# Attention loop rebuilt: mask off TensorE, half-width values products in one run per step

### Which function is being tuned?

```python
qkv = x @ W_in + b_in
q, k, v = jnp.split(qkv.reshape(B, L, H, 3 * Dk), 3, axis=-1)
attn = jnp.einsum('bihd,bjhd->bijh', q, k) * scale
attn = attn * mask - NEG * (1.0 - mask)
attn = jax.nn.softmax(attn, axis=2)
res = jnp.einsum('bijh,bjhd->bihd', attn, v)
res = res.reshape(B, L, H * Dk) @ W_out + b_out
return res + x
```

### What does the change do?

TensorE no longer applies the mask. VectorE adds a mask tile while it takes the maxima of the 8 chunks on the diagonal, and GpSimd sets the masked probabilities of 8 blocks to zero. `weigh` takes each 128-column block of probabilities as two products of 64 columns, into two halves of the PSUM partitions, over 66 instead of 96 moving columns, reading the values in place. Step n weighs head n - 1, all in one run behind the seventh chunk of scores; the probabilities have two buffers. The maxima are transposed in two halves. High and low parts are made for queries and keys together, and SyncE instead of GpSimd issues their moves. The loops are written out. The core of the diff:

```diff
-VW = 96
-MAX_AT = 64
-MAX_END = MAX_AT + TB
+VW = 66
+MAX_AT = (64, 96)
+QT = 4
+HEADS = B * H
...
+            def mask_probs(n, diagonal):
+                for c in diagonal:
+                    block = p_t[n % 2][:, s_first[c]:s_first[c] + P]
+                    pool.wait_ge(probs_ready, n * NS + c + 1)
+                    pool.affine_select(block, block, pattern=[[1, P]], compare_op=ALU.is_ge, fill=no_share, base=0, channel_multiplier=-1).then_inc(probs_masked, 1)
...
+            def low_parts(n, c):
+                cols = slice(HALF * c, HALF * (c + 1))
+                dve.wait_ge(qk_hi_ready, n * 2 + c + 1)
+                if n and c == 0:
+                    dve.wait_ge(rows_moved[(n - 1) % B], ((n - 1) // B + 1) * 64)
+                    dve.wait_ge(scores_moved[(n - 1) % B], ((n - 1) // B + 1) * 32)
+                dve.scalar_tensor_tensor(out=qk_lo[:, cols], in0=pj[c][:], scalar=b_heads[:, n // B:n // B + 1], in1=qk_hi[:, cols], op0=ALU.add, op1=ALU.subtract).then_inc(qk_lo_ready, 1)
+            def maxima(n, first, end):
                 for m, (j, c, width) in enumerate(m_chunks[:end]):
                     if m < first:
                         continue
                     dve.wait_ge(rows_done, n * NM + m + 1)
-                    if j < 4:
-                        to = max_cols[:, MAX_AT + j:MAX_AT + j + 1]
+                    if j < QT:
+                        to = max_cols[0][:, MAX_AT[0] + j:MAX_AT[0] + j + 1]
                     else:
-                        to = max_part[:, 2 * (j - 4) + c:2 * (j - 4) + c + 1]
-                    dve.tensor_reduce(to, sm[m % 2][:, 0:width], AX.X, ALU.max, negate=True).then_inc(rows_used, 1)
-                if end < NM:
-                    return
-                dve.wait_ge(rows_used, n * NM + NM)
-                pairs = max_part[:].rearrange("p (j c) -> p j c", c=2)
-                dve.tensor_tensor(max_cols[:, MAX_AT + 4:MAX_END].unsqueeze(2), pairs[:, :, 0:1], pairs[:, :, 1:2], ALU.min).then_inc(max_ready, 1)
...
+            def max_rows(n, half):
+                at = slice(MAX_AT[half], MAX_AT[half] + QT)
+                dve.wait_ge(max_turned[half], n + 1)
+                to = query_lm[n % B][at, HALF * half:HALF * (half + 1)].rearrange("p (t q) -> p t q", q=P)
+                diagonal = ident[at, at].unsqueeze(2).broadcast_to([QT, QT, P])
+                dve.tensor_tensor(to, (pj[0], sm[0])[half][at, 0:P].unsqueeze(1).broadcast_to([QT, QT, P]), diagonal, ALU.mult).then_inc(max_row_ready[half], 1)
...
+            def vector_step(n):
+                if n + 1 < HEADS:
+                    maxima(n + 1, 0, 1)
+                if n >= 2:
+                    divide(n - 2, 1)
+                if n + 1 < HEADS:
+                    maxima(n + 1, 1, 2)
+                if n + 2 < HEADS:
+                    low_parts(n + 2, 0)
+                if n + 1 < HEADS:
+                    maxima(n + 1, 2, 3)
+                if n + 2 < HEADS:
+                    low_parts(n + 2, 1)
+                if n + 1 < HEADS:
+                    maxima(n + 1, 3, 6)
+                    max_rows(n + 1, 0)
+                    maxima(n + 1, 6, NM)
+                if n >= 1:
+                    divide(n - 1, 0)
+                if n + 1 < HEADS:
+                    max_rows(n + 1, 1)
...
-                on_diag = P * j < HALF * c + width and P * j >= HALF * c
...
-                mm = pe.matmul(to[:, 0:cols], query_hh[b][:, P * j:P * (j + 1)], key_hl[b][:, HALF * c:HALF * c + cols], start=True, stop=not on_diag)
-                if on_diag:
-                    mm = pe.matmul(to[:, width - P:width], ident_b[:], mask_b[:], start=False, stop=True)
-                mm.then_inc(rows_done, 1)
...
+                pe.matmul(sm[m % 2][:, 0:cols], query_hh[b][:, P * j:P * (j + 1)], key_hl[b][:, HALF * c:HALF * c + cols], start=True, stop=True).then_inc(rows_done, 1)
+            def turn_maxima(n, half):
+                if half == 0:
+                    pe.wait_ge(rows_used, n * NM + QT)
+                    pe.wait_ge(qk_lo_ready, min(n + 1, HEADS - 1) * 2 + 2)
+                else:
+                    pe.wait_ge(max_ready, n + 1)
+                end = MAX_AT[half] + QT
+                pe.transpose((pj[0], sm[0])[half][0:end, 0:P], max_cols[half][:], ident[:]).then_inc(max_turned[half], 1)
...
-                mm = pe.matmul(to, key_hl[b][:, keys], query_hh[b][:, queries], start=False, stop=not on_diag)
-                if on_diag:
-                    mm = pe.matmul(st[c % 2][:, before:before + P], mask_b[:], ident_b[:], start=False, stop=True)
-                mm.then_inc(scores_done, 1)
+                pe.matmul(to, key_hl[b][:, keys], query_hh[b][:, queries], start=False, stop=True).then_inc(scores_done, 1)
...
-                c = chunk_of[half, j]
-                pe.wait_ge(probs_ready, n * NS + c + 1)
-                for i in range(j + 1):
-                    c = chunk_of[half, i]
-                    at = s_first[c] + P * j - s_chunks[c][2]
-                    mm = pe.matmul(pv[half][:, VW * (j % 4):VW * (j % 4 + 1)], p_t[:, at:at + P], v_head[b][:, i, :], start=(i == 0), stop=(i == j))
-                if j % 4 == 3:
-                    mm.then_inc(pv_done[half], 1)
...
+            def weigh(n, first, end):
+                b, hd = n % B, n // B
+                pe.wait_ge(probs_masked, (n + 1) * TB)
+                if n and first == 0:
+                    pe.wait_ge(o_ready, 2 * n)
+                for j in range(first, end):
+                    half = j // QT
+                    for i in range(j + 1):
+                        c = chunk_of[half, i]
+                        at = s_first[c] + P * j - s_chunks[c][2]
+                        for rows in (0, DK):
+                            mm = pe.matmul(pv[half][rows:rows + DK, VW * (j % QT):VW * (j % QT + 1)], p_t[n % 2][:, at + rows:at + rows + DK], v_all[:, b * TB + i, hd // 2, VW * (hd % 2):VW * (hd % 2 + 1)], start=(i == 0), stop=(i == j))
+                if end == TB:
+                    mm.then_inc(pv_done, 1)
+            def tensor_step(n):
                 def rows(m):
-                    if not final:
-                        score_rows(hd + b, 1 - b, m)
-                scores(hd, b, 0)
-                scores(hd, b, 1)
+                    if n + 1 < HEADS:
+                        score_rows(n + 1, m)
+                def weighed(first, end):
+                    if n:
+                        weigh(n - 1, first, end)
+                if n + 2 < HEADS:
+                    project(n + 2, 0)
                 rows(0)
+                if n + 2 < HEADS:
+                    project(n + 2, 1)
+                scores(n, 0)
                 rows(1)
-                for j in range(3):
-                    weigh(hd, b, j)
-                    scores(hd, b, j + 2)
-                    rows(j + 2)
-                scores(hd, b, 5)
-                weigh(hd, b, 3)
+                scores(n, 1)
+                scores(n, 2)
+                rows(2)
+                scores(n, 3)
+                rows(3)
+                scores(n, 4)
+                rows(4)
+                scores(n, 5)
                 rows(5)
-                for c in range(6, NS):
-                    scores(hd, b, c)
-                    rows(c)
-                if not last:
-                    if b == 0:
-                        pe.wait_ge(w_head_split, hd * 2 + 4)
-                    project(hd + 1, b, 0)
-                weigh(hd, b, 4)
-                if not final:
-                    turn_maxima(hd + b, 1 - b)
-                if not last:
-                    project(hd + 1, b, 1)
-                for j in range(5, TB):
-                    weigh(hd, b, j)
+                scores(n, 6)
+                weighed(0, TB)
+                if n + 1 < HEADS:
+                    turn_maxima(n + 1, 0)
+                scores(n, 7)
+                rows(6)
+                scores(n, 8)
+                rows(7)
+                scores(n, 9)
+                rows(8)
+                scores(n, 10)
+                rows(9)
+                scores(n, 11)
+                rows(10)
+                rows(11)
+                if n + 1 < HEADS:
+                    turn_maxima(n + 1, 1)
```

More of the change, by code:

```diff
@@ L137, in tower @@
         arena_r = sb("arena_r", [P, 8 * L], F32R)
[L140 to L143, removed]
+        p_t = [part(4608 * i, s_first[NS]) for i in range(2)]
+        v_all = part(9216, NT, H // 2, 2 * VW)
+        mask_w = part(17664, HALF)
+        masked_rows = part(18176, HALF)
         query_hh = [arena_r[:, L * i:L * (i + 1)] for i in range(0, 2)]
@@ L149, in tower @@
         key_h1 = [arena_r[:, L * i:L * (i + 1)] for i in range(6, 8)]
[L151 to L167, removed]
+        o_t = [part(20480 + 512 * i, HALF) for i in range(2)]
+        tok_sel = part(0, B * L)
+        tok_tab = part(2048, D)
+        seen = part(2176, VOCAB, NFR, rows=slice(0, N_FFT))
```

(205 more changed lines are left out.)

131 lines of the change are left out of this document (40 added, 91 removed).

### What did one profiled run look like?

The page is one execution under the profiler, slowest core; times in us unless marked ns, Lnnn a source line. Parts: engine busy times, 40 slices in busy tenths (PEclk is TensorE's granted clock), DMA queues, the critical chain, the costliest instruction groups (busy, mean ns, idle before and its releaser), DMA issues.

```text
span 719.5 us, 13139 instructions
## 1 busy us (share of the span) xinstructions
PE 666.7 (93%) x4615; PEld 578.9 (80%) x4615; DVE 347.6 (48%) x918; ACT 298.4 (41%) x528; POOL 142.3 (20%) x189
## 2 busy tenths in 40 slices
PE   3787999999999999999997899999985999999997
PEld 2665888888888888888885788988774889899997
DVE  3645666666666666664165822212248824222222
ACT  2372454545454545443333334444311544433331
POOL 9416111111111111130001711112102200112110
PEclk9897999999999999999999899999996899999999
DMA  5140222222222223220000001021000000110010
GB/s 188 38 88 5 46 48 44 47 44 47 44 47 44 47 44 86 60 44 15 1 1 1 1 30 30 29 58 30 30 30 1 0 1 1 30 59 29 29 45 29
DMA packets 24128, 26.86 MB, mean 37 GB/s; under 512 B 5321, under 2 KB 18385, under 8 KB 24050
## 3 DMA queue, kind: packets, MB, share of 16 engines
q0 software_dynamic: 3840, 12.59, 8.5%
q1 hardware_dynamic: 20260, 13.90, 6.5%
HBM read 12.84 MB, written 1.05 MB: 19 GB/s over the span
## 4 chain that ended last, share of the span: by engine, by line
PE 85%; DVE 9%; ACT 2%; issue 1%; POOL 1%; DMA 0%; SPq 0%; DVEq 0%; ACTq 0%; POOLq 0%
PE bank L1190 18%; PE bank L1326 17%; PE bank L1093 7%; PE bank L1095 6%; PE bank L1094 6%; PE bank L1150 6%; PE bank L1171 6%; PE bank L1172 5%; PE bank L1465 4%; PE bank L1174 1%; PE bank L1152 1%; DVE ln L790 1%; DVE stats L779 1%; PE bank L1275 1%; PE bank L1087 1%
## 5 line engine op out<-in xcount | busy, mean ns | idle before, releaser
L1326 PEld LDWEIGHTS bank<-w,arena 128*128 128x128 f32 (+1 forms) x1088 | 136.1, 187 | 18.2 <-DVE arena L970 4.8
L1326 PE MATMUL bank<-w,arena 128*128 128x128 f32 (+1 forms) x1088 | 145.6, 279 | 4.9 <-DVE arena L970 4.1
L666 ACT ACTIVATE arena<-bank 128x512 f32<-128x512 f32 x192 | 92.2, 490 | 128.7 <-PE bank L1174 88.3
L1190 PE MATMUL bank<-arena 128*128 128x96 f32 x1152 | 144.9, 276 | 0.4 <-ACT arena L666 0.4
L1190 PEld LDWEIGHTS bank<-arena 128*128 128x128 f32 x1152 | 140.6, 193 | 4.2 <-issue 0.5
L829 DVE TENSOR_REDUCE max_part<-bank 128x1 f32<-128x512 f32 (+3 forms) x128 | 73.6, 588 | 33.8 <-PE bank L1150 18.6
L715 ACT ACTIVATE arena<-bank,b 128x512 f32<-128x512 f32 (+2 forms) x96 | 51.6, 545 | 72.9 <-PE bank L1095 72.8
L1150 PE MATMUL bank<-arena_r 128*128 128x512 f32 (+1 forms) x192 | 77.0, 412 | 3.7 <-DVE max_part L829 3.0
L1171 PE MATMUL bank<-arena_r 128*128 128x512 f32 x192 | 78.4, 408 | 1.8 <-DVE arena_r L841 1.4
L970 DVE SCALAR_TENSOR_TENSOR arena<-bank,wsel_f,arena 128x128 f32<-128x128 f32 (+1 forms) x72 | 25.0, 349 | 89.0 <-PE bank L1326 88.6
L1172 PE MATMUL bank<-arena_r 128*128 128x512 f32 x192 | 67.1, 350 | 0.0
(11 more groups left out here) (202 smaller groups left out, 1116.5 us busy)
## 6 DMA issues: line engine op xcount, KB each, us to landing
arena_r<-k_high_up POOLq DMA_DIRECT2D x32, 256.0 KB, 4.0
arena_r<-arena_r POOLq DMA_DIRECT2D x16, 256.0 KB, 2.9
w<-in_w_f SPq DMA_DIRECT2D x16, 256.0 KB, 2.8
w<-in_w_g SPq DMA_DIRECT2D x16, 256.0 KB, 2.8
inverse<-in_inverse SPq DMA_DIRECT2D x1, 896.0 KB
fwd_pair<-in_fwd_pair SPq DMA_DIRECT2D x1, 768.0 KB
w_head<-in_w_qk SPq DMA_DIRECT2D x8, 64.0 KB, 1.7
hidden<-h SPq DMA_DIRECT2D x1, 512.0 KB, 3.2
```

The source lines that it names most:

```text
L666: act.activation(p_t[:, s_first[c]:s_first[c] + width], st[c % 2][:, before:before + width], ACT.Exp, scale=DK ** -0.5).then_inc(probs_rea ...
L1190: mm = pe.matmul(pv[half][:, VW * (j % 4):VW * (j % 4 + 1)], p_t[:, at:at + P], v_head[b][:, i, :], start=(i == 0), stop=(i == j))
L1326: mm = pe.matmul(bank[2 + k % RING[layer]][0:rows, 0:D], hid[:, c, P * t:P * t + rows], w2[i][:, c, :], start=(c == 0), stop=(c == FC - 1))
```

### How long did it take before?

| | us |
|---|---|
| median of three timed runs | 720.51 (720.22 to 721.89) |
| span of the profiled execution | 719.5 |
| PE / DVE / ACT / POOL busy in the span | 666.7 / 347.6 / 298.4 / 142.3 |
| six steps from 81.90 to 192.02 | 110.12 |
| in them PE / DVE / ACT / POOL busy | 109.40 / 71.61 / 54.89 / 17.76 |

### Did it help?

The edit cost 8.7% of the run time.

The changed kernel took 783.72 us (median of 4 runs, 782.09 to 785.83) beside 721.13 us (720.22 to 721.89) for the kernel before: ratio 1.0875, 95% interval 1.0849 to 1.0902. The profiled execution spans 782.7 us at a mean granted clock of 0.888, against 719.5 us at 0.964.

The account below looks back on a forecast made before the run. VectorE's work and waits, no longer TensorE, were to set a step of 11 + 4 + 2 = 17 us; 720.5 - 17 (14 steps) - 4 (first step) gave about 700 us, range 680 to 730.

Parts of the forecast that it names:

- 11 + 4 + 2 = 17 us: Attention loop step: VectorE's work 11 us, its idle time 4 us, handshakes 2 us; a gain near 1.2 us a step.
- handshakes at the start: Step's start on VectorE: about 2 us more idle, where low parts wait for the first exponentials.
- VectorE's 4 us of idle time behind the run: After the sixth maximum, VectorE's next work hangs on a transpose behind the whole values run: about 4 us idle.
- TensorE's work of about 12 us a step: Attention loop: TensorE left with about 12 us of work a step, no longer setting the step.
- the 1.6 us: TensorE in the attention loop: the 16 mask products go, an estimated 1.6 us a step.
- The values product: TensorE: halves start together, 0.06 us a pair over 66 columns, 4.3 us a step instead of 8 us.
- The strongest way to the other side: Dearer masked maximum or lower clock from TensorE's idle time: step 19 us, kernel 735 us; slower overall had chance 0.21.
- The gain of the rest: Whole kernel: 17 us gained over 14 steps plus some 4 us in the first step, from 720.5 us.
- the 6 us forecast: Attention loop: 6 us a step that TensorE's own sum would give, most of it going to VectorE's waits.

### Why was the prediction wrong?

The main cause of the slower kernel is that the moves of queries and keys between partitions came onto TensorE's path: it waits 68.7 us for them in 14 steps, where it waited for none before. The program lets them start only when the last scores of the head two earlier have been computed from the two buffers, and the first row chunk of the next step needs them. Before, 42 of the 72 passes of the values product stood at the step's end and covered them; with the product in one run in the middle only one projection is left there. With the moves left out the kernel took 706.8 us instead of 783.7; with the run put at the step's end, all work kept, it took 722.5 us. The moves also got longer: six issued by SyncE instead of three by GpSimd, and the ones awaited first take 8.1 us from the first issue to the last landing instead of 4.4. Putting one of the six behind another that is awaited sooner gave 765.3 us; the rest of that share was not measured by itself.

- **The step that failed** is the sum of a step: "11 + 4 + 2 = 17 us", VectorE's work, its idle time behind the run, and handshakes at the start. It put the moves at nothing, without a reason. The profile before shows no wait for them, because the block that the change takes away from the step's end covered them. The measured step is 23.25 us; with the moves left out it is 17.67 us.
- **That the sum then holds to 0.7 us is partly luck.** It took VectorE's 4 us of idle time behind the run as time that each step pays. VectorE does idle 4.63 us there, and 4.54 us without the moves. But with the moves left out, splitting the run in three removed 0.3 us from a step at the full clock (17.37 to 17.06 us) and 8.4 us from the kernel (706.8 to 698.4 us), part of which goes with a clock that fell in some steps with one run only.
- **TensorE's work of about 12 us a step** was too low. The prediction's own terms, 18.2 less 1.6 for the mask and 3.7 for the values product, give 12.9 us; no row stands beside the 1.6 us, and no run measured them alone. With the moves left out TensorE was busy 15.2 us of a step of 17.67 us at a clock of 1.00, as the profile counts busy time, against 18.2 us before.
- **The values product** at 0.06 us a pair and 4.3 us a step: right, 60 ns and 4.35 us. The records of the two 64-column halves of a pair start 7 ns apart, their weight loads too, and the next pair starts 58 ns after the first. The page "TensorEngine Tiling (Array Packing)" of the Trainium skill states, in its section "Tiling Modes", that different tiles, the independent parts of the array, can load weights and multiply in parallel; the trace agrees, with these starts.
- **The strongest way to the other side** named a dearer masked maximum and a lower clock, 735 us by its count (2 us more in each of 14 steps give 728). The masked maximum is not dearer in a way that matters: 0.68 us and a read of 0.08 us over 512 columns, against 0.69 us for a plain one. The clock did fall, to 0.80 over three steps of the loop, but behind the waits: with the moves left out it was 0.94, at the same work on TensorE. It adds to the loss. Of the 76.9 us that go with the moves 68.7 us are the wait itself; the other 8 us were not measured apart. Among them is the clock: the seven matmuls behind one wait took 2.73 us where they took 1.48 us without the moves. Against it, TensorE then waits longer for ScalarE and VectorE.
- **The gain of the rest** was put at about 20 us: without its moves the rebuilt loop is 13.8 us faster than the kernel before, and with all work kept and the run at the step's end it is no faster (722.5 against 720.6 us). About 3 us a step of busy time are off TensorE (18.2 to 15.2 us) instead of the 6 us forecast, and of a step of 17.67 us it is idle 2.45 us, 1.14 us of that for the transpose of the maxima.

### What carries over to other kernels?

Before a block of work is moved, list what ran beside it: a DMA that shows no wait in the profile may be hidden by just that block, and has to be priced from its first possible start (here the last read of its buffer) to its landing, 8.1 us here. With two buffers that are read to the end of a step and needed at the start of the next, something independent of about that length has to close the step; here a run of 4.4 us at the end took the waits from 68.7 to 16.3 us. Of several transfers behind such a release, the ones awaited first go first: here one issue less ahead of them was worth 18.4 us.

### What did the runs show of the hardware?

An issue of a 256 KB move on SyncE took 0.46 us for the first of six and 0.60, 0.66, 1.29, 1.21 and 1.24 us for the others. With landing, the first five take 8.1 us. The three that GpSimd issued before took 0.55, 0.55 and 0.51 us to issue.

At nearly equal busy time of TensorE the granted clock differed. Two kernels left out the moves of queries and keys for heads 2 to 15; one had the values product in one run a step, the other in three. The windows view of both (us, busy by engine, PEclk, DMA share, GB/s), first the one with one run:

```profile
150.00:290.00 140.00, 122.51 (x1463) 91.82 (x1457) 79.99 (x224) 50.87 (x107) 20.11 (x67) 0.94 0.04 10
```

and the one with three:

```profile
150.00:290.00 140.00, 123.18 (x1556) 93.70 (x1554) 84.22 (x237) 55.61 (x116) 20.81 (x70) 1.00 0.04 11
```

TensorE is busy 122.5 and 123.2 of 140 us, yet the clock was 0.94 in one and 1.00 in the other. In the one with 0.94 it fell to 1.2 GHz near 232 us although TensorE's longest wait in the 20 us before was 1.14 us. In the changed kernel, with its waits of 5 us, three steps from 163.65 to 233.27 us had 0.80, and behind the wait that ends at 218.19 the matmuls ran at the low level, 1.2 GHz (512 columns in 0.43 us).
